# Two blocks of a perceiver on one core: value copies and one key part moved on ScalarE, a value tile moved on TensorE, the first stack fetched per batch

## The diff under test

ScalarE: `key_hi(6)` stands ahead of the three index copies instead of behind them; `value_out(3)` stands after the Gelu table load and ahead of the third layer norm's copy, instead of ahead of the index attention's exponentials; `value_out(5)` stands after the copy of the queries' high part, instead of ahead of the fourth layer norm's copy. TensorE: `values(3)` stands after the index attention's output projection, where 4 of 10 `awake` products are left out. The sync queue: a batch's share of the first stack is fetched directly after the stores of this batch's keys; before, both shares came after both batches' stores.

```diff
@@ sync
                 for a in range(3):
                     sp.dma_start(kdram[:, a, :, b, :], kparts[:, b, a, :]).then_inc(sem(f"k_out{b}"), 16)
-            for b in range(B):
                 sp.wait_ge(sem(f"k_out{b}"), 48)
                 first_stack(b)
             stack(1)
@@ scalar
             ln_turned_of(1, 0, bank(5)[:, 0:128])
             ln_turned_of(1, 1, bank(4)[:, 0:128])
+            key_hi(6)
             for j in range(2):
                 act.wait_ge(sem("iq_ps"), j + 1)
                 act.activation(iqT[:, 256 * j:256 * (j + 1)], bank((2, 5)[j])[:, 0:256], ACT.Identity,
                                bias=w("wC", "biq")[:, j:j + 1]).then_inc(sem("index_T"), 1)
             act.wait_ge(sem("iq_ps"), 3)
             act.activation(ikT, bank(3)[:, 0:256], ACT.Identity, bias=w("wC", "bik")).then_inc(sem("index_T"), 1)
-            key_hi(6)
...
             key_hi(7)
-            for i in range(4):
+            for i in range(3):
                 value_out(i)
...
             act.preload_act_table(ACT.Gelu_apprx_tanh)
+            value_out(3)
             ln_turned(2, bank(4)[:, 0:256])
...
             act.preload_act_table(ACT.Exp)
-            for i in range(4, 6):
-                value_out(i)
-
-
+            value_out(4)
             ln_turned(3, bank(4)[:, 0:256])
             act.wait_ge(sem("q3_ps"), 1)
             act.activation(qp[:, 0, :], bank(5)[:, 0:256], ACT.Identity, bias=w("wE", "bq")).then_inc(
                 sem("q3_hi"), 1)
-            for i in range(6, 8):
+            for i in range(5, 8):
                 value_out(i)
@@ tensor
             ins.then_inc(sem("lg_ps"), 1)
-            values(3)
             pe.wait_ge(sem("ld_sel"), 16)
...
-            awake(10, to=2)
+            values(3)
+            awake(6, to=2)
             ln_turn(2)
```

## The computation

```python
x = x + _L0_xattn_ref(_layernorm(x), ctx, ...)     # one head, max over queries, W_l of 4*128
x = x + _L0_attn_ref(_layernorm(x), ...)           # see below
x = x + _L0_ffn_ref(_layernorm(x), ...)            # gelu(x@w1+b1)@w2 times the sum of the top 2 gates
x = x + _L1_xattn_ref(_layernorm(x), ctx, ctx, mask, ...)  # 16 heads of 8, keys and values from ctx
x = x + _L1_attn_ref(_layernorm(x), ...)           # 16 heads of 8, rotary
x = x + _L1_ffn_ref(_layernorm(x), ...)            # 8 experts of 64, top 2

def _L0_attn_ref(x, ...):
    Q, K, V = jnp.split(x @ w_qkv.T + b_qkv, 3, axis=-1)      # then rope on Q and K
    iq = (x @ w_iq.T + b_iq).reshape(B, S, 4, 64)
    ik, iw = x @ w_ik.T + b_ik, x @ w_iw.T + b_iw
    head_scores = relu(einsum('bhqd,bkd->bhqk', iq, ik))
    index_scores = einsum('bhqk,bqh->bqk', head_scores, iw)   # the top 32 keys of a query are kept
    attn = softmax(Q K^T * scale + attn_bias)
    return attn @ V @ w_o.T + b_o

def _L1_xattn_ref(query, key, value, mask, ...):
    q, k, v = proj(query, Wq, bq), proj(key, Wk, bk), proj(value, Wv, bv)
    scores = where(mask == 0, -1e9, q k^T / sqrt(8))
    return softmax(scores) v @ Wo.T + bo
```

## Baseline

| | |
|---|---|
| median of 3 runs | 208.05 us (207.62 to 209.52) |
| profiled execution | 207.29 us, span 205.4 us |
| TensorE busy | 184.9 us, 90% |
| VectorE busy | 148.9 us, 72% |
| ScalarE busy | 125.5 us, 61% |
| GpSimd busy | 42.4 us, 21% |
| granted TensorE clock | 0.998 |
| chain that ended last | TensorE 69%, VectorE 15%, issue 5%, ScalarE 4% |

### One profiled run, no edit

The page is one execution under the profiler, slowest core; times in us unless marked ns, Lnnn a source line. Parts: engine busy times, 40 slices in busy tenths (PEclk is TensorE's granted clock), DMA queues, the critical chain, the costliest instruction groups (busy, mean ns, idle before and its releaser), DMA issues.

```text
span 205.4 us, 4775 instructions
## 1 busy us (share of the span) xinstructions
PE 184.9 (90%) x1861; PEld 116.7 (57%) x1866; DVE 148.9 (72%) x356; ACT 125.5 (61%) x209; POOL 42.4 (21%) x115
## 2 busy tenths in 40 slices
PE   4999997997796998899999999999999999888983
PEld 4649793886464634455556555555565456336543
DVE  2565767799654499999999999999996244866561
ACT  2056534565252444889988898898989923335440
POOL 5000253164403010111111111111111016800200
PEclk9999999999999999999999999999999999999999
DMA  5999999400065796134351608000000000000001
GB/s 132 346 298 337 399 415 402 188 3 2 0 212 189 180 158 158 49 80 77 59 99 27 131 3 152 6 0 3 3 2 3 3 0 0 0 0 3 0 0 32
DMA packets 6919, 21.32 MB, mean 104 GB/s; under 512 B 1284, under 2 KB 2436, under 8 KB 5956
## 3 DMA queue, kind: packets, MB, share of 16 engines
q1 hardware_dynamic: 6464, 20.63, 34.9%
q10 hardware_dynamic: 432, 0.36, 0.7%
HBM read 17.72 MB, written 3.28 MB: 102 GB/s over the span
## 4 chain that ended last, share of the span: by engine, by line
PE 69%; DVE 15%; issue 5%; ACT 4%; POOL 3%; DMA 1%; DVEq 0%; POOLq 0%; ACTq 0%
PE psum L1177 64%; DVE pmx L1012 8%; PE psum L1227 2%; POOL kparts L408 1%; DMA x<-in_x 1%; ACT P L525 1%; PE psum L1183 1%; POOL rstd L388 1%; POOL PT L421 1%; DVE ctxT L1071 1%; DVE h L770 1%; PE psum L1705 1%; PE psum L1266 1%; DVE PT L910 1%; PE psum L1571 0%
## 5 line engine op out<-in xcount | busy, mean ns | idle before, releaser
L1012 DVE TENSOR_REDUCE pmx<-psum 128x1 f32<-128x512 f32 x128 | 80.7, 684 | 7.7 <-PE psum L1177 7.5
L662 ACT ACTIVATE PT<-psum 128x1024 f32<-128x1024 f32 x64 | 64.0, 1024 | 6.5 <-PE psum L1177 4.1
L1177 PE MATMUL psum<-kst,qs 51*128 51x512 bf16 x128 | 40.7, 383 | 5.0 <-DVE pmx L1012 4.5
L1177 PE MATMUL psum<-qs,kst 51*128 51x128 bf16 x512 | 38.5, 218 | 0.1
L1177 PE MATMUL psum<-PT,vext 128*32 128x256 f32 x512 | 38.0, 388 | 0.0
L1177 PEld LDWEIGHTS psum<-qs,kst 51*128 51x128 bf16 x512 | 26.3, 94 | 2.0 <-ACT PT L662 1.0
L1177 PEld LDWEIGHTS psum<-kst,qs 51*128 51x128 bf16 x128 | 11.8, 93 | 23.7 <-DVE pmx L1012 12.2
L449 POOL CAST mt<-nmx 128x2 bf16<-128x2 f32 x16 | 3.1, 192 | 73.3 <-DVE nmx L1006 73.3
L1177 PEld LDWEIGHTS psum<-PT,vext 128*32 128x32 f32 x512 | 11.5, 108 | 6.8 <-ACT PT L662 0.5
L1177 PE MATMUL psum<-sel,identb 128*128 128x512 bf16 (+1 forms) x49 | 12.3, 343 | 0.3 <-issue 0.2
L641 ACT ACTIVATE qs<-psum 3x128 bf16<-3x128 f32 x32 | 8.5, 266 | 5.2 <-PE psum L1177 4.9
(11 more groups left out here) (238 smaller groups left out, 293.7 us busy)
## 6 DMA issues: line engine op xcount, KB each, us to landing
k_stack_dram<-kparts SPq DMA_DIRECT2D x6, 512.0 KB, 5.9
kst<-k_stack_dram SPq DMA_DIRECT2D x14, 192.0 KB
ctxT<-in_ctxT SPq DMA_DIRECT2D x4, 512.0 KB, 6.2
kst<-in_mask SPq DMA_DIRECT2D x2, 1024.0 KB, 12.3
kst<-k_stack_dram SPq DMA_DIRECT2D x14, 128.0 KB
kst<-k_stack_dram SPq DMA_DIRECT2D x18, 64.0 KB
wG<-in_wG SPq DMA_DIRECT2D x1, 772.0 KB, 16.2
sel<-in_sel SPq DMA_DIRECT2D x1, 768.0 KB, 8.7
```

The source lines that it names most:

```text
L662: act.activation(pt_ring[:, n % 4, :], bank(2 + 2 * (n % 2), 2), ACT.Exp, scale=DH ** -0.5).then_inc(sem("p3"), 1)
L1012: v.tensor_reduce(pmx[:, u % 4, e, c:c + 1], ring_ps("tile", m), AX.X, ALU.max).then_inc(sem("s_red"), 1)
L1177: return pe.matmul(o, lhsT, rhs, start=start, stop=stop, **kw)
```

## On the chip

New time over old: 0.9935, so faster.

| | before | after |
|---|---|---|
| median of 8 runs each, side by side | 208.05 us (207.39 to 209.52) | 206.41 us (206.21 to 207.07) |
| ratio, 95% interval | | 0.9935 (0.9915 to 0.9956) |
| profiled execution | 207.29 us, span 205.4 us | 206.58 us, span 204.8 us |
| TensorE, VectorE, ScalarE busy | 184.9, 148.9, 125.5 us | 184.6, 149.1, 125.7 us |
| first score product of the loop | 70.17 us | 69.28 us |

The kernel is faster by 0.65%: 1.35 us by the ratio, 1.64 by the two medians. The busy times are within 0.3 us of each other, so the gain is in waits.

A forecast was written before the change was run, and what follows sets the result against it. The prediction took a chain of small dependent steps through all engines to bound the kernel around the change; gains of 0.45, 0.1 and 0.75 us sum to 1.3, so 208.05 - 1.3 = 206.75, predicted 206.7 us, range 205.8 to 207.8.

The forecast's parts named there:

- the loop's start to move the end one for one: Score loop from about 70 us: TensorE or the row maxima end every wait, so its start shifts the end equally.
- the term of value tile 5: Last layer norm ahead of the loop: query projection's 1.11 us wait goes, TensorE pauses about 0.3 us; gain 0.75 us.
- Index scores: VectorE's 1.04 us wait for key tile 6 shrinks until the second Relu limits the third index term; gain about 0.45 us.
- Softmax: Fourth value copy leaves the place before the exponentials, but the second batch's row maximum ends only at 48.04; gain 0.1 us.
- The fetch of the first stack: Sync queue ahead of the loop: the earlier fetch ends no wait, since first scores follow their queries without idle.
- The way to the slower side: Held sync queue or value tile past the layer norm starts the loop a microsecond late: about 209.0 us; over 1% slower 0.04.

## Review

### Why the prediction was right, and where a step missed

The forecast was 206.7 us with 1.3 us gained; measured were 206.41 us and 1.35 us by the ratio (0.9935, 0.9915 to 0.9956). The lengths within the traces give 1.22 us. Two lengths are used below. The *index stage* goes from the start of the second copy of the index attention's layer norm to the start of ScalarE's copy of the turned probabilities: 13.99 us before, 13.66 after. The *stage ahead of the loop* goes from there to the first score product: 21.04 before, 20.15 after.

The forecast took the loop's start to move the end one for one. That held: from the first score product to ScalarE's last copy it took 130.70 us before and after.

**Main cause: value tile 5 out of the last layer norm's way.** In the kernel before ScalarE first waited for value tile 5 and copied it from 65.36 us, so that the layer norm's transposed tile, whose product had ended at 64.37 (63.93 + 0.44), was copied only at 65.85; the query projection, and behind it two value tiles and the loop, stood in that line. With the tile's copy behind the queries' copy, the layer norm's copy starts at 64.40 and the first score product comes 0.89 us earlier (20.15 us against 21.04 in the stage ahead of the loop). With this edit alone in the kernel before, this stage was 20.14 us and the ratio 0.9965 (0.9954 to 0.9976); with this edit alone taken out of the change it was 21.04 again and the ratio 0.9995 (0.9970 to 1.0021). That is shown, not argued: it is 0.89 of the 1.22 us. The ready layer norm copy stood 1.48 us (64.37 to 65.85) behind a copy that nobody needed at once and that the program had placed first. The Trainium skill states (Perfetto Trace Analysis, section "Tensor Engine Instruction (MATMUL, LD_WEIGHTS)") that the execution queues of ScalarE, VectorE and GpSimd are strictly first in, first out; the trace agrees, since ScalarE ran the two copies in that order.

**The term was sized at 0.75 us and measured 0.89.** This is the term of value tile 5. I took the 1.11 us for which TensorE stood idle ahead of the query product as the gain, and put about 0.3 us against it for a pause: value tile 7 shares its bank with tile 5 and has to wait until that is copied. In fact the product starts 1.28 us earlier (66.38 to 65.10), since it now also closes up to the tile ahead of it, and the bank wait of value tile 7 gives back 0.43 us (tiles 6 and 7 take 2.38 us instead of 1.95), although the visible idle is only 0.16 us; 1.28 - 0.43 is 0.85, and the other 0.04 us lie in small differences between products. That this bank wait is what was given back is shown: with tile 5 copied between the two copies, tiles 6 and 7 took 1.95 us again and the stage ahead of the loop was another 0.47 us shorter (19.68 us).

**Index scores: the step "gain about 0.45 us" missed.** The key tile's high part moved ahead of the three index copies was to bring VectorE's index terms, and with them the rest of the stage, about 0.45 us forward. The first half of it held: the high part of key tile 6 fits ScalarE's gap, VectorE gets to its index terms 0.48 us earlier (5.57 us after the layer norm's copy against 6.05), and no more, since the second Relu sets their start. But I let the 0.45 us pass through the top-32 search to the end unchecked. The mask behind it also waits for the attention's logits product, which TensorE ran behind value tiles 1 and 2, at a place that did not move (10.38 us after the layer norm's copy before, 10.35 after). That product ended at 46.13 us before (45.52 + 0.61), ahead of the mask at 46.40, and at 46.43 after (45.82 + 0.61), just ahead of the mask at 46.47: now it ended VectorE's wait, and 0.25 us were left at the row maximum. Two runs show it: with key tile 6 put back the index stage grew by 0.24 us only (13.66 to 13.90), and with the logits product moved ahead of value tile 2 it shrank by another 0.22 us (to 13.44).

**Softmax: 0.1 us forecast, 0.09 measured** (13.99 us before, 13.90 with all of the change but key tile 6). Value tile 3 was to be out of the way of the exponentials; its copy ran from 47.12 us before and held the first batch's. That one now runs at once, but the second batch's still waits for its row maximum. What is left of the gain stands behind it, by the order in the program and the rows: the first batch's transposition, and the four `awake` products that the program puts between it and the second batch's, are out of the way earlier. No run moved tile 3 alone, so the 0.09 us are a remainder.

**The fetch of the first stack: no gain forecast, none found.** With both batches' fetches behind both batches' stores again, both lengths were the same to 0.01 us. The second batch's share still starts only when its key stores have landed (65.50 us). The issues of those stores ended at 56.95 + 2.71 = 59.66 us, and the queue waited 5.84 us more for them to land. The Trainium skill states that the profile's window of such an issue leaves out the movement of the data (Perfetto Trace Analysis, section "Summary: the profiler window per engine type"); the trace agrees.

**The way to the slower side** (a held sync queue, or the moved value tile running past the layer norm) did not come: the sync queue had the next stack out at 67.67 us against 67.55, and the moved tile 3 was copied at 52.52 + 0.60 = 53.12 us, before the layer norm's copy at 55.14.

So the sum owes its closeness in part to luck, as errors of opposite sign partly cancelled: 0.45 + 0.1 + 0.75 = 1.3 was forecast, 0.24 + 0.09 + 0.89 = 1.22 measured.

### What to carry to other kernels

When a copy that nobody needs soon stands ahead of one that the chain needs, move it behind, but look up who needs its buffer next: a free slot one step earlier (here between two copies that the chain needs) made the stage ahead of the loop 0.47 us shorter still, by its length in the trace; the times did not separate it. Follow an early arrival to every later join: at each wait for two producers the gain is cut to the slack of the other one, so read when the other arrives before you carry the gain on. Where effects are tenths of a microsecond, measure lengths between two instructions of one trace; here they separated effects that the times could not.

### What the runs showed that I had not expected

The lengths repeat far better than the times. Over eight traces of eight kernels the part from the first score product to ScalarE's last copy took 130.67 to 130.72 us, and the part from VectorE's first row maximum to the copy that opens the index stage took 27.03 to 27.04 us. The start does not repeat: that first row maximum came between 8.11 us (before) and 9.40 us (the kernel with the fetch put back), 1.3 us apart, although VectorE's own input to it was ready in all of them (its operation starts at 6.3 to 6.5 us). These two rows are of VectorE in those two kernels:

```profile
8.11 0.69 DVE L809 TENSOR_REDUCE pm<-psum 128x1 f32<-128x512 f32 x1 [1.22 <-PE psum L1177]
```

```profile
9.40 0.69 DVE L807 TENSOR_REDUCE pm<-psum 128x1 f32<-128x512 f32 x1 [2.50 <-PE psum L1175]
```

The products that feed it wait in the program for that input and for the first piece of the context load, so I take the load's landing to be what varies. Three of the traces name it: TensorE stood idle for the context load for 0.43 us in the kernel with the fetch put back, 0.82 with value tile 5 moved alone and 0.79 with it put back. In the other five no such idle is shown, and no run was made to test it. The spread of the start is as large as the whole gain of this change, and the profiled pair (205.4 and 204.8 us of span) showed only 0.6 of the 1.22 us: the kernel after lost 0.33 us at the start, and about 0.3 us in the store of the output (2.0 against 2.3 us of wait for it).
